# A three-layer interaction network on one core: layer 1's end moved to earlier banks, transposes moved to DMA

**Profile.** One profiled execution on the slowest core, in us unless ns is written; L12 is line 12 of the kernel. 1 busy time (PEld: TensorE's weight loads), 2 busy tenths in 40 slices (PEclk: granted clock), 3 DMA queues, 4 the chain that ended last, 5 costly groups with the idle time before them and its releaser, 6 DMA issues.

```text
span 2643.3 us, 68465 instructions
## 1 busy us (share of the span) xinstructions
PE 2448.0 (93%) x13789; PEld 1356.8 (51%) x13789; DVE 2326.6 (88%) x9306; ACT 2038.6 (77%) x7502; POOL 2016.2 (76%) x2008
## 2 busy tenths in 40 slices
PE   1699999999999999999999999999999999999998
PEld 0355555555555555555555555555555555555553
DVE  4489999999999999899999999999999999999996
ACT  1478878878788788788787887887888878878875
POOL 7488888777778888777778888877777777777774
PEclk6799999999999999999999999999999999999999
DMA  4000000000000000000000000000000000000000
GB/s 156 3 4 2 3 3 2 0 0 0 0 1 3 3 2 2 1 0 0 0 0 2 3 2 3 2 0 0 0 0 0 0 0 0 0 0 0 0 1 1
DMA packets 11038, 13.21 MB, mean 5 GB/s; under 512 B 5460, under 2 KB 9175, under 8 KB 11000
## 3 DMA queue, kind: packets, MB, share of 16 engines
q1 hardware_dynamic: 4856, 9.68, 1.1%
q0 software_dynamic: 6144, 3.16, 0.9%
HBM read 12.82 MB, written 0.00 MB: 5 GB/s over the span
## 4 chain that ended last, share of the span: by engine, by line
PE 66%; DVE 18%; issue 9%; DVEq 2%; ACT 0%
PE y L398 51%; PE m L381 11%; DVE acc L686 10%; PE m L372 3%; DVE pooled L739 2%; DVEq L86 2%; DVE acc L680 2%; DVE ends L686 1%; DVEq L739 1%; DVE mpw L727 1%; DVE lo L732 1%; DVE acc L682 0%; DVE mp L719 0%; DVE tot L715 0%; PE m L389 0%
## 5 line engine op out<-in xcount | busy, mean ns | idle before, releaser
L398 PE MATMUL y<-whi,xT 128*128 128x512 f16 x6144 | 2026.9, 380 | 3.8 <-DVE acc L686 3.2
L505 ACT ACTIVATE work<-y,xc 128x128 f32<-128x128 f32 x5632 | 1600.9, 386 | 432.8 <-PE y L398 417.9
L686 DVE SCALAR_TENSOR_TENSOR acc<-y,xc,acc 128x128 f32<-128x128 f32 x5632 | 1694.1, 341 | 208.7 <-PE y L398 205.3
L283 POOL TENSOR_TENSOR part<-part,work 128x512 f32<-128x512 f32 x896 | 1138.2, 1270 | 337.6 <-ACT work L505 288.8
L398 PE MATMUL y<-wlo,xT 128*128 128x512 f16 x3072 | 1165.5, 379 | 0.0
L398 PEld LDWEIGHTS y<-whi,xT 128*128 128x128 f16 x6144 | 601.6, 98 | 583.9 <-DVE acc L686 8.5
L381 PEld LDWEIGHTS m<-wsq,work 128*128 128x128 f32 x2560 | 389.1, 193 | 92.9 <-issue 1.4
L398 PEld LDWEIGHTS y<-wlo,xT 128*128 128x128 f16 x3072 | 301.0, 98 | 204.9 <-issue 0.6
L279 POOL TENSOR_TENSOR part<-work 128x512 f32<-128x512 f32 x256 | 325.8, 1273 | 102.6 <-ACT work L505 100.9
L381 PE MATMUL m<-wsq,work 128*128 128x128 f32 x2560 | 391.5, 276 | 0.4 <-ACT work L523 0.4
L372 PE MATMUL m<-x0T,sel 96*128 96x128 f16 x1280 | 136.8, 221 | 110.9 <-DVE pooled L739 108.8
(11 more groups left out here) (88 smaller groups left out, 1270.0 us busy)
## 6 DMA issues: line engine op xcount, KB each, us to landing
emb<-tbl,ids_sb POOLq DMA_INDIRECT x192, 2.4
xx<-w SPq DMA_DIRECT2D x4, 768.0 KB, 9.3
work<-w SPq DMA_DIRECT2D x4, 768.0 KB, 15.3
wt_sb<-W_top SPq DMA_DIRECT2D x1, 768.0 KB
w1s<-w_pair SPq DMA_DIRECT2D x1, 640.0 KB
w1b<-w_pair_t SPq DMA_DIRECT2D x1, 640.0 KB
wt_sb<-W_top SPq DMA_DIRECT2D x1, 512.0 KB
sel<-select SPq DMA_DIRECT2D x1, 240.0 KB
```

Source lines behind the costliest of these rows:

```text
L283: pool.tensor_tensor(a[:], a[:], p[:, m, :], ALU.add).then_inc(s, 1)
L398: ins = nc.tensor.matmul(dst[:], xT[layer][:, a, :], w[layer][:, cols], start=i == 0, stop=i == 2)
L505: nc.scalar.activation(prods[layer][:, a, k * P:(k + 1) * P], bank[:, k * P:(k + 1) * P], ACT.Copy, scale=xc[layer][:, parity, j:j + 1]).t ...
L686: ins = nc.vector.scalar_tensor_tensor(dst, y, col, mine, ALU.mult, ALU.add)
```

**Old kernel.**

| what | value |
|---|---|
| median of 3 runs | 2644.53 us (2643.16 to 2645.55) |
| the profiled execution's own time | 2645.17 us |
| span of the profile | 2643.3 us |
| TensorE matmul (PE) busy | 2448.0 us, 93% |
| TensorE weight load (PEld) busy | 1356.8 us, 51% |
| VectorE (DVE) busy | 2326.6 us, 88% |
| ScalarE (ACT) busy | 2038.6 us, 77% |
| GpSimd (POOL) busy | 2016.2 us, 76% |

**Reference program.**

```python
def _cin_layer(xi, x0, W, b):
    Fi, F0 = (xi.shape[1], x0.shape[1])
    Wr = W.reshape(Fi, F0, -1)
    out = jnp.einsum('nie,nje,ijo->noe', xi, x0, Wr) + b[None, :, None]
    return jax.nn.relu(out)
...
for W, b in ((W1, b1), (W2, b2), (W3, b3)):
    xs.append(_cin_layer(xs[-1], x0, W, b))
return jnp.concatenate(xs, axis=1).sum(axis=-1)
...
h = jnp.concatenate([z, dense_ctx], axis=1)
h = jnp.maximum(h @ W_top1 + b_top1, 0.0)
h = jnp.maximum(h @ W_top2 + b_top2, 0.0)
y = h @ W_top3
```

**Modification.** The transposes of the fields and of the high and low halves become DMA transposes that the sync engine issues in a loop of its own, from SBUF to SBUF; the transposed halves have two buffers each, by the tile's parity, and the field halves are padded with zeros from 96 to 128 columns. TensorE's transposes and ScalarE's copies of them out of PSUM are gone. Layer 1's end moves: on VectorE its output is formed at bank 3 instead of 5, scaled at 7 instead of 9, its low half and its accumulation over E come at bank 9 instead of 12; on ScalarE the relu is at bank 4 instead of 6 and the high half at 8 instead of 10. The accumulation of layer 3 moves from bank 7 to 11. The squaring of the field's unit moves from VectorE to ScalarE, and the product for mpw becomes a tensor_scalar with the second operand as its scalar.

```diff
         xs0 = sb("xs0", [P, 2, F])
-        x0hl = sb("x0hl", [P, 2, 2 * F], f16)
-        x0T = sb("x0T", [2 * F, P], f16)
+        x0hl = sb("x0hl", [P, 2, P], f16)
+        x0T = sb("x0T", [P, P], f16)
         mx0, sc0 = sb("mx0", [P, 2, 2]), sb("sc0", [P, 2])
...
         lo = [sb(f"lo{l}", [P, P], f16) for l in (1, 2)]
-        xT = [sb(f"xT{l}", [P, 2, P], f16) for l in (1, 2)]
+        xT = [sb(f"xT{l}", [P, 2, 2, P], f16) for l in (1, 2)]
         acc = [sb(f"acc{l}", [P, CHAINS * P]) for l in (2, 3)]
...
         s_lo = [sem(f"lo{l}_ready") for l in (1, 2)]
-        s_xt, s_xts = [sem(f"xT{l}_in_psum") for l in (1, 2)], [sem(f"xT{l}_saved") for l in (1, 2)]
+        s_xt = [sem(f"xT{l}_ready") for l in (1, 2)]
         s_y = [sem(f"y{l}_ready") for l in (2, 3)]
...
                 sp.dma_start(bt2_sb[:], bt2.rearrange("(c p) -> p c", p=P)).then_inc(s_top, 16)
+            def transpose_x0(t, parity):
+                wait(sp, s_x0lo, t + 1)
+                wait(sp, s_zt, t * 3)
+                sp.dma_start(x0T[:], x0hl[:, parity, :], transpose=True).then_inc(s_x0t, 16)
+            def transpose_x(l, t, parity):
+                wait(sp, s_lo[l], t + 1)
+                wait(sp, s_y[l], (t - 1) * BANKS)
+                sp.dma_start(xT[l][:, parity, 0, :], hi[l][:], transpose=True).then_inc(s_xt[l], 16)
+                sp.dma_start(xT[l][:, parity, 1, :], lo[l][:], transpose=True).then_inc(s_xt[l], 16)
+            def step(v, parity):
+                t0, t1, t2 = v + 3, v + 2, v + 1
+                if active(t0):
+                    transpose_x0(t0, 1 - parity)
+                if active(t1):
+                    transpose_x(0, t1, parity)
+                if active(t2):
+                    transpose_x(1, t2, 1 - parity)
+            for v in range(-4, TILES):
+                step(v, v % 2)
             sp.wait_ge(s_ys, 1)
...
+            pool.memset(x0hl[:], 0.0).then_inc(s_x0pad, 1)
             pool.memset(eye32[:], 0.0).then_inc(s_const, 1)
...
-            def transpose_x0(t, parity):
-                wait(pe, s_x0lo, t + 1)
-                wait(pe, s_xts[0], t - 1)
-                nc.tensor.transpose(misc[1][0:2 * F, 0:P // 2].bitcast(f16), x0hl[:, 1 - parity, :],
-                                    eye16[:]).then_inc(s_x0t, 1)
             def pair_sums(t, g):
...
                 if g == 0:
-                    wait(pe, s_x0ts, t + 1)
-                    wait(pe, s_xts[1], t - 2)
+                    wait(pe, s_x0t, (t + 1) * 16)
+                    wait(pe, s_zts, (t - 1) * 3 + 1)
                 elif g == 1:
...
                     ins = nc.tensor.matmul(misc[PAIR_BANK[g]][:, (k % 4) * P:(k % 4 + 1) * P],
-                                           sel[:, k * P:(k + 1) * P], x0T[:], start=True, stop=True)
+                                           sel[:, k * P:(k + 1) * P], x0T[0:2 * F, :], start=True, stop=True)
                 ins.then_inc(s_zt, 1)
...
-            def transpose_x(l, t):
-                wait(pe, s_lo[l], t + 1)
-                dst = misc[1][:, 0:P].bitcast(f16)
-                nc.tensor.transpose(dst[:, 0:P], hi[l][:], eye16[:])
-                nc.tensor.transpose(dst[:, P:2 * P], lo[l][:], eye16[:]).then_inc(s_xt[l], 1)
-            def y_item(layer, t, m):
+            def y_item(layer, t, m, parity):
                 if m == 0:
-                    wait(pe, s_xts[layer], t + 1)
+                    wait(pe, s_xt[layer], (t + 1) * 32)
                 dst = ybank[(layer * BANKS + m) % RING]
...
                 for i, (a, w) in enumerate(((0, whi), (0, wlo), (1, whi))):
-                    ins = nc.tensor.matmul(dst[:], xT[layer][:, a, :], w[layer][:, cols], start=i == 0, stop=i == 2)
+                    ins = nc.tensor.matmul(dst[:], xT[layer][:, parity, a, :], w[layer][:, cols], start=i == 0, stop=i == 2)
                 ins.then_inc(s_y[layer], 1)
...
                 for n in range(2 * BANKS):
-                    if n == 0 and active(t0):
-                        transpose_x0(t0, parity)
                     if n in PAIRS_AT and active(t0):
...
                         layer1(t1, n - 1)
-                    if n == 6 and active(t3):
-                        if active(t0):
-                            wait(pe, s_x0ts, t0 + 1)
-                        elif active(t2):
-                            wait(pe, s_xts[0], t2 + 1)
-                        else:
-                            wait(pe, s_xts[1], t3)
-                        transpose_x(1, t3)
-                    if n == 18 and active(t1):
-                        if active(t0):
-                            wait(pe, s_zts, t0 * 3 + 1)
-                        else:
-                            wait(pe, s_xts[1], t3 + 1)
-                        transpose_x(0, t1)
                     layer, tile = (0, t2) if n < BANKS else (1, t3)
...
                         bank_free(v, n)
-                        y_item(layer, tile, n % BANKS)
+                        y_item(layer, tile, n % BANKS, (1 - parity, parity)[layer])
...
-            wait(pe, s_xts[1], TILES)
+            wait(pe, s_zts, TILES * 3)
             h1bank = [misc[0], misc[1], ybank[3], ybank[4]]
...
             act.wait_ge(s_setup, SETUP)
+            act.wait_ge(s_x0pad, 1)
...
                 wait(act, s_xs0, t + 2)
-                wait(act, s_x0t, t)
+                wait(act, s_x0t, t * 16)
                 nc.scalar.activation(x0hl[:, :, 0:F], xs0[:], ACT.Copy).then_inc(s_x0hi, 2)
-            def save_x0(t):
-                wait(act, s_x0t, t + 1)
-                wait(act, s_zt, t * 3)
-                nc.scalar.activation(x0T[:], misc[1][0:2 * F, 0:P // 2].bitcast(f16), ACT.Copy).then_inc(s_x0ts, 1)
+            def x0_unit(t):
+                wait(act, s_x0, t * 2 + 3)
+                wait(act, s_pre[0], t)
+                nc.scalar.activation(msq[:], mp0[:], ACT.Square).then_inc(s_msq, 2)
...
                 wait(act, s_fma[l], (t - 1) * FMAS[l])
-                wait(act, s_xt[l], t)
+                wait(act, s_xt[l], t * 32)
                 nc.scalar.activation(hi[l][:], outp[l], ACT.Copy, scale=sc[l][:]).then_inc(s_hi[l], 1)
...
                                      ACT.Copy, scale=mpw[l][:]).then_inc(s_xc[l], 1)
-            def save_x(l, t):
-                wait(act, s_xt[l], t + 1)
-                wait(act, s_y[l], t * BANKS)
-                nc.scalar.activation(xT[l][:].rearrange("p a c -> p (a c)"), misc[1][:, 0:P].bitcast(f16),
-                                     ACT.Copy).then_inc(s_xts[l], 1)
...
                         products(1, t3, n - BANKS, parity)
-                    if n == 0 and active(t0):
-                        save_x0(t0)
-                    if n == 6 and active(t3):
-                        save_x(1, t3)
-                    if n == 6 and active(t1):
+                    if n == 4 and active(t1):
                         relu(0, t1)
-                    if n == 8 and parity == 0 and active(v + 4):
+                    if n == 6 and parity == 1 and active(v + 3):
+                        x0_unit(v + 3)
+                    if n == 10 and parity == 0 and active(v + 4):
                         x0_hi(v + 4)
-                    if n == 10 and active(t1):
+                    if n == 8 and active(t1):
                         hi_part(0, t1)
...
                         relu(1, t2)
-                    if n == 19 and active(t1):
-                        save_x(0, t1)
                     if n == 21 and active(t2):
...
                     wait(dve, s, done + 2)
+                    wait(dve, s_msq, t)
                     nc.vector.tensor_scalar(mp0[:].bitcast(u32), mx0[:, 1, :].bitcast(u32), EXPONENT, None,
...
                     nc.vector.reciprocal(sc0[:], mp0[:]).then_inc(s, 1)
-            def x0_unit(t):
-                wait(dve, s_x0, t * 2 + 3)
-                nc.vector.tensor_tensor(msq[:], mp0[:], mp0[:], ALU.mult).then_inc(s_msq, 2)
...
                     wait(dve, s_xc[l], t)
-                    nc.vector.tensor_tensor(mpw[l][:], mp[l][:], wpow[:], ALU.mult).then_inc(s, 1)
+                    nc.vector.tensor_scalar(mpw[l][:], mp[l][:], wpow[:], None, ALU.mult).then_inc(s, 1)
...
                 wait(dve, s_hi[l], t + 1)
-                wait(dve, s_xt[l], t)
+                wait(dve, s_xt[l], t * 32)
                 nc.vector.scalar_tensor_tensor(lo[l][:], outp[l], sc[l][:], hi[l][:], ALU.mult,
...
                                 merge(1, t3 - 1, 1)
-                        if n == 5 and k == 3 and active(t1):
+                        if n == 3 and k == 3 and active(t1):
                             pre1(t1, parity)
-                        if n == 7 and k == 0 and active(t3 - 1):
-                            over_e(2, t3 - 1)
-                        if n == 7 and k == 3 and parity == 1 and active(v + 3):
-                            x0_unit(v + 3)
+                        if n == 7 and active(t1):
+                            scale(0, t1, k)
```

(7 more changed lines are left out.)

**Outcome.** New time over old: 0.9506, so faster.

The changed kernel takes 2513.93 us (2512.87 to 2514.7) against 2644.76 us: 0.9506 of the time before, 95% interval 0.9489 to 0.9522, 131 us less. The profiled execution took 2512.87 us, with a span of 2511.1 us. The forecast was 2512 us, between 2488 and 2585.

What follows compares the result with a forecast made beforehand. The prediction took TensorE, with one wait per tile, to bound the steady loop. It summed 0.84 + 0.29 = 1.13 us over about 127 tiles, 143 us, less 10 us for the ends: 2512 us, range 2488 to 2585.

Steps and rivals of the forecast that it cites:

- The wait and its size: Second group of pair sums waits for VectorE's accumulation to free the bank; moving it removes the whole 0.84 us a tile.
- The transposes on TensorE: Five TensorE transposes a tile, 0.06 us each, go away: 0.29 us a tile.
- The two ends of the pipeline: Filling and emptying the pipeline exposes some DMA latency: 10 us taken back from the gain.
- both are beside the path, so I count nothing for them: ScalarE losing three copies, VectorE a 128x1 product and the squaring: counted as nothing.
- The strongest way to end slower: Transpose pair needs some 10.5 us; TensorE waits 1.5 us starting both layers, tile 21.7 us, kernel about 2885; slower chance 0.10.

**Why the prediction was right, and where it was not.**

The main cause: TensorE waited once a tile, 108.8 us over the run, for VectorE to add layer 1's output over E and so free the bank that the second group of pair sums needs. The change puts that addition three banks earlier. With this move alone (layer 1's steps and layer 3's addition at their new banks), transposes and all else as before, the kernel took 2535.37 us against 2644.3, 109 us of the 131; the wait fell from 117 times to once between 100 and 2400 us.

**The wait and its size.** The prediction read 0.84 us a tile from the waits, took it for the whole of the wait and let it vanish: 107 us over 127 tiles. The move alone measured 109. That match is the average of unequal stretches, which the prediction did not tell apart: between 2000 and 2200 us, without gathers, the move took 0.99 us off a tile (19.60 to 18.61), with the four pair sums behind the wait falling from 0.40 to 0.23 us as part of it; between 1300 and 1500 us, with gathers, it took off 0.76 (19.63 to 18.87).

**The transposes on TensorE.** It priced five a tile at 0.06 us, 0.29 us or 37 us. In a kernel that still had the wait but the cheap product, putting them on DMA (and the squaring on ScalarE) took 2593.53 to 2555.61 us, 38 us, 8 of them as a shorter wait. Behind the move and the product, it took only the ratio of 0.9572 to 0.9506, about 17 us, and behind the move with the old product nothing (2535.37 and 2536.62 us): this term was too large where it was added. In the stretch without gathers the tile does fall from 18.57 to 18.33 us; from 100 to 1700 us, for most of which GpSimd gathers rows, it falls only from 18.75 to 18.61. What holds it up there is not shown: GpSimd's largest group of additions is in the chain of that stretch both with the transposes on TensorE (6.6%) and without (2.7%). The two ends of the pipeline cost 6.3 us more after than before, where 10 were estimated.

**The step that failed: "both are beside the path, so I count nothing for them."** This was said of ScalarE's copies, VectorE's 128x1 product and the squaring. The product, which VectorE does not lose but does in a cheaper form, twice a tile, was on the path. In the kernel before it stood ahead of the addition that TensorE waited for, and alone as tensor_scalar it took 51 us off (2593.53 us). In the changed kernel, with the old product put back alone, the kernel took 2536.62 us, 22.7 more. That this comes through the ring, whose banks VectorE frees later, is argued and not shown by itself: VectorE was busy 191.09 of 200 us against 184.51, and the waits of TensorE's weight loads for its multiply-adds were 63.3 us instead of 24.9. Without the product the forecast of 2512 would have missed by 25 us. So it was in part luck that the total came so near: behind the move, product and transposes together brought 21 us, where the transposes alone were put at 37 and the two ends at a cost of 10.

**Two limits close together.** Without gathers, a tile took 18.61 us with the move alone, 18.55 with move and DMA transposes, 18.57 with move and cheap product, and 18.33 with all three; from 100 to 1700 us it took 18.81, 18.77, 18.75 and 18.61. So taking off either the transposes or the slow product alone brings next to nothing, and both together 0.2 to 0.3 us. The reading that fits is that two limits lie close together at about 18.6 us: TensorE's work with its transposes (18.33 and five times 0.06), and VectorE with its slow product. What the squaring's move to ScalarE adds was not parted from the transposes.

**The strongest way to end slower** that the prediction named was a pair of transposes that lands too late, 10.5 us after the low half. The trace after shows the pair issued 1.14 us apart and landing 2.2 and 2.3 us after issue, about 3.5 us for both and inside the estimate of 3 to 5; the halves shown are wanted some 5 us later still, and between 100 and 2400 us TensorE's matmuls waited for a transposed half once, 1.5 us. The Trainium skill, "Advanced Engine Details and Errata", section "X-Bar Transpose (TRN2)", says that transposing DMAs are as fast as regular ones; the gathers of the kernel before landed in 2.4 us, which goes with it as far as these two kinds compare.

**What is left.** A tile takes 18.33 us of TensorE's work and 18.50 on average. Between 1300 and 1500 us, with gathers, it takes 168.6 / 9 = 18.73, and GpSimd's largest group of additions is 5.1% of the chain there and none of it between 2000 and 2200 us; no run took the gathers or the additions away.

**What to carry to other kernels.**

A wait in the trace was worth about its time a tile when the releaser was moved ahead of it, and everything that the releasing engine does without a pause ahead of that release can be on the path too, however small: follow the chain back through the releaser before counting an operation as nothing. When two engines need almost the same time for a tile, price the removals together, not one by one: each alone brought nothing here that the intervals tell apart, and both brought 21 us. A transpose that has some banks of slack can go by DMA, if the time from its input to its first reader is measured to be longer than the landing of the pair.

**What the runs showed of the hardware that was not expected.**

The product of two 128x1 columns on VectorE took 141 to 1028 ns before (median 555), and as tensor_scalar with the second column as its scalar 194 to 208 ns. At the places below it ends with a GpSimd addition. VectorE's product and the additions in the timeline of the kernel before (start us, us; x2 is two in a row):

```profile
1348.00 1.27 POOL L283 TENSOR_TENSOR part<-part,work 128x512 f32<-128x512 f32 x1
1348.70 0.59 DVE L727 TENSOR_TENSOR mpw<-mp,wpow 128x1 f32<-128x1 f32 x1
...
1405.24 2.69 POOL L283 TENSOR_TENSOR part<-part,work 128x512 f32<-128x512 f32 x2 [0.47 <-ACT work L505]
1407.42 0.52 DVE L727 TENSOR_TENSOR mpw<-mp,wpow 128x1 f32<-128x1 f32 x1
...
1418.17 1.27 POOL L283 TENSOR_TENSOR part<-part,work 128x512 f32<-128x512 f32 x1
1418.44 1.01 DVE L727 TENSOR_TENSOR mpw<-mp,wpow 128x1 f32<-128x1 f32 x1
```

The addition ends at 1349.27 and the product at 1349.29; the others at 1407.93 and 1407.94, and at 1419.44 and 1419.45. The Trainium skill, "SBUF — State Buffer", section "Who interferes with whom", says that a VectorE instruction with two SBUF inputs contends with a GpSimd instruction that reads SBUF, that the port pair the two engines share is an exclusive lock, and that the order of issue decides who blocks. The trace agrees at these three places, where the addition starts first, and with the form that has one tensor input the spread is gone (194 to 208 ns); no run took GpSimd's additions away to show it by itself.

TensorE's matmuls can be shown as busy for all of a stretch, 200.00 of 200 us, while the tile takes 0.22 us longer than its work: with the old product put back the waits stood in the rows of the weight loads, 9.4 us in these 200 against none. The time from one tile's instruction to the next tile's showed it, and the busy share did not.
